# Graph network on one core: the table of edge sums stored so that a partition's four rows lie side by side

**Profiler page.** One profiled execution on the slowest core, in us unless ns is written; L12 is line 12 of the kernel. 1 busy time (PEld: TensorE's weight loads), 2 busy tenths in 40 slices (PEclk: granted clock), 3 DMA queues, 4 the chain that ended last, 5 costly groups with the idle time before them and its releaser, 6 DMA issues. The chain is left out here.

```text
span 7783.3 us, 84572 instructions
## 1 busy us (share of the span) xinstructions
PE 4191.2 (54%) x17469; PEld 3014.0 (39%) x17469; DVE 4643.2 (60%) x7671; ACT 3276.4 (42%) x7915; POOL 5404.3 (69%) x5389
## 2 busy tenths in 40 slices
PE   3688887888887663444444444444244444444450
PEld 2455555555554453333333333333233333333330
DVE  5699999999999663444433344443334344433357
ACT  1488888888887342222222222212122222222221
POOL 2577777777776636777777777546677777777737
PEclk8699999999998887777777777767677777777765
DMA  8666666666666687777667777623667777666747
GB/s 197 185 197 196 196 197 196 197 197 195 197 196 180 179 219 207 218 218 212 211 212 214 218 218 218 185 59 79 181 211 217 218 218 215 210 212 213 218 135 209
DMA packets 1206006, 1526.84 MB, mean 196 GB/s; under 512 B 255490, under 2 KB 1027400, under 8 KB 1205410
## 3 DMA queue, kind: packets, MB, share of 16 engines
q1 hardware_dynamic: 952514, 846.84, 34.5%
q0 software_dynamic: 253408, 679.03, 32.1%
HBM read 789.92 MB, written 735.67 MB: 196 GB/s over the span
## 5 line engine op out<-in xcount | busy, mean ns | idle before, releaser
L1675 POOL DMA_INDIRECT gb_g<-table,ix_g x3136 | 2993.6, 955 | 958.5 <-issue 919.3
L621 POOL DMA_INDIRECT gb<-table,ix x1568 | 1701.3, 1085 | 501.1 <-issue 469.2
L1704 PE MATMUL po<-gb_g,sel_g 128*128 128x256 f32 x6272 | 1641.5, 425 | 486.3 <-DVE gb_g L1798 477.4
L1704 PEld LDWEIGHTS po<-gb_g,sel_g 128*128 128x128 f32 x6272 | 1291.8, 215 | 809.6 <-issue 430.9
L1742 ACT ACTIVATE ost_g<-po 128x512 f32<-128x512 f32 x1568 | 934.6, 597 | 1178.7 <-PE po L1704 1125.3
L1758 DVE TENSOR_TENSOR_SCAN fs<-start_f,pW 128x128 f32<-128x128 f32 (+1 forms) x98 | 41.2, 421 | 2025.6 <-PE pW L1683 2025.6
L1683 PE MATMUL pW<-ident,elc 128*128 128x128 f32 x98 | 46.6, 475 | 1839.6 <-ACT elc L1716 1839.6
L1798 DVE TENSOR_TENSOR gb_g<-gb_g,pW 128x1024 f32<-128x1024 f32 x784 | 951.7, 1214 | 0.0
L652 PE MATMUL po<-msg,sel 128*128 128x256 f32 x3144 | 892.4, 433 | 4.4 <-DVE msg L793 4.4
L1716 ACT ACTIVATE elc<-gb_g 128x128 f32<-128x128 f32 x98 | 42.1, 430 | 1724.9 <-DMA gb_g<-table,ix_g 1724.9
L1683 PEld LDWEIGHTS pW<-ident,elc 128*128 128x128 f32 x98 | 17.9, 182 | 1878.9 <-ACT elc L1716 1878.9
(11 more groups left out here) (267 smaller groups left out, 5964.2 us busy)
## 6 DMA issues: line engine op xcount, KB each, us to landing
sums<-ost_g SPq DMA_DIRECT2D x784, 528.0 KB
sums<-ost SPq DMA_DIRECT2D x393, 512.0 KB, 3.3
gb_g<-table,ix_g POOLq DMA_INDIRECT x3136
gb<-table,ix POOLq DMA_INDIRECT x1568, 2.9
table<-f SPq DMA_DIRECT2D x48, 520.0 KB, 7.6
x<-in_x SPq DMA_DIRECT2D x50, 256.0 KB, 6.8
at<-in_rbf SPq DMA_DIRECT2D x100, 128.0 KB
hT_d<-hT SPq DMA_DIRECT2D x49, 256.0 KB, 2.7
```

The costliest lines, as they stand in the source:

```text
L621: eng.indirect_dma_start(out=gb[:, g, j, :, :].rearrange("p a c -> p (a c)"), out_offset=None, in_=q.table0[:, :], in_offset=bass.Indirect ...
L1675: eng.indirect_dma_start(out=gb[:, p, j, :], out_offset=None, in_=q.table1[:, :], in_offset=bass.IndirectOffsetOnAxis(ap=ix[:, p, j:j + 1] ...
L1704: ins = eng.matmul(po[2 * (k % 2) + x][:, j, :], sel[:, k % 4, 2 * x + j, :], gb[:, p, tl, 0:D], start=True, stop=True)
```

**Timings so far.**

| what | value |
|---|---|
| median of 3 runs | 7777.59 us (7775.72 to 7787.81) |
| profiled execution, its own time | 7785.12 us |
| span of the profile | 7783.3 us |
| busy: PE / VectorE / ScalarE / GpSimd | 54% / 60% / 42% / 69% |
| transfers by SyncE's queue (q1) | 952514 packets, 846.84 MB, 34.5% of 16 engines' span |
| transfers by GpSimd's queue (q0) | 253408 packets, 679.03 MB, 32.1% |
| granted TensorE clock, mean | 0.769 |
| stores of sums | 784 of 528.0 KB, 393 of 512.0 KB |

**Reference program.**

```python
# layer 0
x0, x1 = up0[snd], up1[snd]                      # gather a sender's row for each edge
m0e = tpw[:,0]*x0*sh0 + tpw[:,3]*einsum(x1, sh1)*inv3
m1e = tpw[:,1]*x0*sh1 + tpw[:,2]*x1*sh0
msg = segment_sum(m, rcv)                        # sum over the edges of a receiver
...
# layer 1, done twice (attention)
e = leaky_relu(el[src] + er[dst], 0.2)
ex = exp(e - segment_max(e, dst)[dst])
out = segment_sum(feat[src] * (ex/denom[dst])[:,:,None], dst)
out = elu(out + b)
```

**Change tried.** A store's row for partition p and tile j of four goes to row 4p + j of its block of 512 rows, where it went to row 128j + p. The row numbers that the stitch and node stages use are remapped accordingly by a new helper, the stitch loads its tails in four transfers, and the senders' indices are laid out in pieces of 32 tiles, so a partition's 32 indices lie side by side.

```diff
+def own_rows(eng, dv, idx, tmp):
+
+    a, b = (tmp[:, k, :] for k in range(2))
+    eng.tensor_scalar(a, idx, 127, 2, ALU.bitwise_and, ALU.logical_shift_left)
+    n = dv.up(eng.tensor_scalar(b, idx, 7, 3, ALU.logical_shift_right, ALU.bitwise_and))
+    eng.wait_ge(dv.sem, n)
+    n = dv.up(eng.tensor_tensor(a, a, b, ALU.bitwise_or))
+    m = dv.up(eng.tensor_scalar(idx, idx, 9, 9, ALU.logical_shift_right, ALU.logical_shift_left))
+    eng.wait_ge(dv.sem, n)
+    eng.wait_ge(dv.sem, m)
+    return dv.up(eng.tensor_tensor(idx, idx, a, ALU.bitwise_or))
...
 # structure, VectorE, ahead of the wait for s_c
+                eng.wait_ge(dv.sem, h)
+                h = own_rows(eng, dv, q.head_idx[:, :], place)
+                eng.wait_ge(dv.sem, f)
+                eng.wait_ge(dv.sem, h)
+                f = own_rows(eng, dv, q.fix_idx[:, :], place)
+                eng.wait_ge(dv.sem, f)
...
 # node_edges, VectorE, at its end
-                    eng.tensor_copy(x[:, :], tr[:, k, :])
+                    n = dv.up(eng.tensor_copy(x[:, :], tr[:, k, :]))
+                eng.wait_ge(dv.sem, n)
+                n = own_rows(eng, dv, q.row_idx[:, :], place)
+                eng.wait_ge(dv.sem, n)
...
 # layer0_edges
-        out_v = q.sums0_x.rearrange("(b j p) c -> b p j c", j=4, p=P)
+        out_v = q.sums0_x.rearrange("(b p j) c -> b p j c", j=4, p=P)
...
-                    eng.dma_start(ix[:, g, :], a["src_cols"][i * B + g, :, :]).then_inc(s_ix[g].sem, 16)
+                    eng.dma_start(ix[:, g, :], a["src_cols"][i, :, 8 * g:8 * g + 8]).then_inc(s_ix[g].sem, 16)
...
 # stitch
-                eng.dma_start(tl[:, :, :], sums.rearrange("(g p e) c -> p g e c", p=TP, e=P)[:, :, P - 1, :]).then_inc(s_tl, 16)
+                tails = sums.rearrange("(g b e j) c -> j b g e c", b=TP // 4, e=P, j=4)
+                for j in range(4):
+                    eng.dma_start(tl[j::4, :, :], tails[j, :, :, P - 1, :]).then_inc(s_tl, 16)
...
 # gat_edges
-        out_v = q.sums1.rearrange("(b j p) c -> b p j c", j=4, p=P)
+        out_v = q.sums1.rearrange("(b p j) c -> b p j c", j=4, p=P)
...
-                    eng.dma_start(ix[:, p, :].rearrange("p (g j) -> p g j", j=8),
-                                  a["src_cols"].rearrange("(s g) p j -> s p g j", g=4)[s, :, :, :]).then_inc(s_ix[p].sem, 16)
+                    eng.dma_start(ix[:, p, :], a["src_cols"][s, :, :]).then_inc(s_ix[p].sem, 16)
...
 # host side
-        "src_cols": srcp.reshape(EP // 1024 + SPARE, 8, P).transpose(0, 2, 1),
+        "src_cols": srcp.reshape(-1, SBT, P).transpose(0, 2, 1),
```

More of the change, by code:

```diff
@@ L164, in structure @@
         hi_i, lo_i = (sb(c, n, [TP, TG], I32) for n in ("hi_i", "lo_i"))
+        place = sb(c, "place", [TP, 2, TG], I32)
         hi, lo = (sb(c, n, [TP, TG]) for n in ("hi", "lo"))
@@ L241, in _ @@
                 eng.wait_ge(dv.sem, g)
-                eng.tensor_copy(q.head_idx[:, :], fi[:, :])
+                h = dv.up(eng.tensor_copy(q.head_idx[:, :], fi[:, :]))
                 f = dv.up(eng.tensor_tensor(fi[:, :], fi[:, :], link[:, :], ALU.add))
@@ L246, in _ @@
                 eng.wait_ge(dv.sem, f)
-                eng.tensor_copy(q.fix_idx[:, :], fi[:, :])
+                f = dv.up(eng.tensor_copy(q.fix_idx[:, :], fi[:, :]))
                 made["whole"] = dv.up(eng.tensor_copy(same[:, :, :], bc(wh[:, :], 2, [TP, TG, P])))
@@ L456, in node_edges @@
         tr = pb(c, "tr", [P, 3, 512])[:, :, 0:P]
+        place = sb(c, "place_e", [P, 2, P], I32)
         line = lambda o: q.behind_d[o:o + P * P].rearrange("(t e) -> t e", e=P)
@@ L897, in _ @@
             def _(eng):
-                eng.wait_ge(s_tl, 16)
+                eng.wait_ge(s_tl, 64)
                 if gat:
```

**Estimate beforehand.** GpSimd's gathers (1.25 us each) were taken to pace the attention edge stages and VectorE the first layer's, with transfers off the path. Terms summed 2 + 1 + 3 - 3 = 3 us; forecast 7780 us, range 7764 to 7796.

**Outcome.** Run time stayed within half a per cent, up by 0.12%.

Over 35 runs each, side by side, the changed kernel took 7791.85 us (7779.23 to 7796.98) and the kernel before 7781.92 us (7771.74 to 7787.81): a ratio of 1.0012, 95% interval 1.0007 to 1.0017. The change costs about 9 us by the ratio (5 to 13 by its interval, 9.9 by the medians) and is within 0.2%. The profiled execution of the changed kernel has a span of 7784.5 us, one of its faster ones, so the two spans differ by 1.2 us only; single executions of either kernel scatter by 16 to 18 us, and the loss has to be read from the stages that show it.

What follows compares the result with a forecast made beforehand.

Steps and rivals of the forecast that it cites:

- the outcome it gave the highest chance: Whole kernel: time within 0.2% of the kernel before, chance 0.79; faster by over 0.2% had 0.11, slower 0.10.
- The transfer engines' relief: Edge stages: fewer, longer store and index pieces lower a transfer load off the path; gathers and VectorE operations stay unchanged.
- Drains and starts: Three stages: the lighter transfer load can shorten their drains and starts, a microsecond or two each, 3 us off the sum.
- The remapping: Row numbers: three times four VectorE operations, at most 421 ns each; under 2 us in the node stage, small ones less.
- Four tail transfers: Each stitch: four transfers in place of one, about 0.35 us an issue against 11.5 us to landing; 1 us more, three times.
- The strongest way to slower: Stitch and output stages: strided tail loads and gathers of spread node rows come 5 to 10 us later at each of three; 7800 us.

**Why the prediction was right, with one term too small.**

The forecast was no change beyond 0.2%, near 7780 us. Measured over 35 runs each: 7791.85 us after and 7781.92 before, a ratio of 1.0012 (1.0007 to 1.0017), so the outcome it gave the highest chance came true, and a real loss of about 9 us stood where it expected 3. Part of this is room and not insight: 0.2% is 15.6 us, so the class holds with a term nearly three times as large as forecast, and 7791.85 us lies 4 us below the end of the range (7796).

**The main cause of the loss is the load of the tails in four transfers instead of one at each of three stitches.** It made the stitches, from the issue of that load to the first scatter of mended rows, 8.4 us longer in all (4.2, 1.7 and 2.5 us). With one transfer again and all else of the change kept the kernel took 0.9994 of the time before (0.9985 to 1.0003); with nothing but the four transfers put into the kernel before it took 1.0014 (1.0005 to 1.0023), and with sixteen of them 1.0053. The time goes into the issuing: SyncE was at it for 4.18, 3.54 and 3.43 us in place of 0.37, 0.35 and 0.35, 10.1 us more, and from the end of the last issue to TensorE's first reading of the tails it was 10 to 12 us in either kernel, and 11 to 12 with sixteen.

- *The transfer engines' relief brings nothing, since GpSimd's gathers and VectorE pace the edge stages.* Right. SyncE's packets fell from 952514 to 462266 and their share from 34.5% to 30.9%, while 3136 gathers of the attention stages kept 2993.6 us busy and 958.5 us idle, and VectorE in the first layer's edge stage went from 2155.98 to 2157.64 us in the same 2200 us window. At a share of 0.71 the transfer engines were loaded, but no one's pace waited for them. This is how a halved packet count disappears: off the path. One reading was off without changing this: the first layer's index loads stay at 128 pieces each, four for 32 tiles, and only those of the attention stages went from 512 pieces to 128. Likewise its 3,930 us of gathers are 3,913 by the busy and issue time that it names (2993.6 + 919.3).
- *Drains and starts give back about 3 us.* Not shown. The change without its four tail loads was between 0.15% faster and 0.03% slower than before, which holds 3 us as well as none. In the two profiles, from the start of an edge stage's last gather to the start of the tail load it is 33.6, 37.7 and 37.6 us before and 33.4, 37.2 and 37.9 us after: 0.4 us in all.
- *The remapping costs under 2 us in the node stage and little in the structure stage.* Right in size, though it counted four VectorE operations a call where there are five: 1.5 us more between the last copy of that stage and the next stage's first instruction. In the structure stage its ten small instructions ran ahead of a wait of 13.52 us of VectorE for a load, so they hid.
- *Four tail transfers cost 1 us more a stitch, 3 us in all, by an issue of 0.35 us each.* This is the step that missed, by its size. That the issues add up on the path was right. But the issue time of one transfer to 112 partitions was taken for that of four strided ones, which are 0.81 us each by the median, and up to 1.42, with short pauses between them; and three further ones were priced where all four are slow. Measured were 8.4 us, near 1 us for every further transfer in each stitch, and about the same price held with sixteen (43.0 us for 45 further transfers).
- *The strongest way to slower: strided tail loads and spread rows come late at each stitch and output stage, 5 to 10 us at each.* Its first half is what happened, at 1.7 to 4.2 us each. The second half did not: with the spread rows kept and the tails in one transfer there was no loss, and the node stages' gathers of rows were busy for 330.4 us before and 329.9 us after.

Blocks of neighbouring partitions cost more than their issues. If what counts were how evenly the rows are shared among the 16 transfer engines, seven transfers of 16 partitions should have been cheap; they made the stitches 24.3 us longer, with the transfer engines busy at 1.09 to 1.15 and only 123 to 135 GB/s moved. After the last issue TensorE waited 15.6 to 15.9 us for the tails, 4 to 6 us more than with one transfer. The Trainium skill's page SBUF — State Buffer, in its section on the DMA port swizzle, states that a transfer's bandwidth depends on how many of the 16 SBUF ports its partitions reach, and its table puts 16 neighbouring partitions on four of them. By that rule such blocks should run at a lower rate, which this trace agrees with, at half of the 262 GB/s of the load in one transfer (GpSimd's gathers counted in, in both). No run here measured a port alone. Seven uneven blocks, of 11, 21, 11, 21, 11, 21 and 16 partitions, were 9.7 us longer still in the stitches; the page DMA: Bandwidth & Descriptors of the Trainium skill, in its section on why a DMA increments its semaphore by 16, has a transfer run on the largest number of engines up to 16 that divides the slowest dimension of both its sides, here the partitions. The sign agrees, but the total times (1.0043 and 1.0041) do not tell the two kernels apart, and the 9.7 us lie in the issuing (23.5 us in all against 12.1), with one issue of 4.7 to 5.7 us in each stitch; after it TensorE waited no longer than with the even blocks.

What stays open: why a strided issue is slower than one to neighbours; why one issue of a group sometimes takes far longer than the others; and why the first stitch loses 4.2 us and the attention stitches 1.7 and 2.5 us. Of the last, 0.6 to 0.8 us is a longer issuing in the first stitch, and some is scatter: with one transfer in either kernel the tails came after 10.8, 11.9 and 11.6 us in one profile and after 10.9, 11.0 and 11.0 us in another.

**What to carry to other kernels.**

A layout that makes a bulk store's pieces four times as long is worth what the transfer engines are worth on the path; read first who paces the stage (here GpSimd at 1.25 us a gather in the attention stages), since a share of 0.71 by itself says nothing. Then look for the reader at a stage boundary that the new layout splits: one load turned into four sits alone on the path there, and each further transfer cost near 1 us, strided, 1.4 us in four blocks of neighbours (12.9 / 9) and 1.3 to 1.9 us in seven (24.3 / 18, 34.0 / 18). If a load must be split, a stride over the partitions looks cheaper than narrow blocks of neighbours; that rests on the stitches of single executions, and seven strided transfers were not run. Take the price of an issue from a transfer of that shape, not from the row of the whole one.

**What the runs showed of the hardware beyond that.**

- SyncE's issue of a load depends on its shape: 0.35 us for 112 partitions in one, 0.43 us (median) to 28 neighbouring partitions, 0.81 us to every fourth partition, 0.75 us to every sixteenth. A single issue of a group can take far longer: up to 5.67 us for the last of seven uneven blocks.
- The same 1568 rows of 1 KB in seven blocks of 16 partitions kept the transfer engines busy at 1.09 to 1.15, and half the GB/s moved that did with one transfer (123 to 135 against 262, GpSimd's gathers beside them counted in). A busy share near or above 1 does not show a good rate; the GB/s beside it has to be read.
